# A decoder layer with routed experts: weighting and residual move from the tail into the expert tiles

## What was changed

The share of each pair is worked out on GpSimd per token tile, beside the routing, and written into the table next to the pair's number (8 bytes for each pair in place of 4). The expert stage turns both out of the table. ScalarE's copy of an answer out of PSUM multiplies by the share. A new VectorE instruction adds the gathered row itself where the pair is its token's first. So the gathered rows are kept until that addition; there are five buffers for them in place of three, and three for answers in place of four. GpSimd's program stores the answers of tile i-4 after the gather of tile i. The tail no longer loads own rows and adds the two answers of a token in one instruction.

```diff
-        self.pair_no = tile("pair_no", [P, TOP, TOKEN_TILES])
+        self.pairs = tile("pairs", [P, TOP, TOKEN_TILES, 2])
+        self.pair_no, self.share = self.pairs[:, :, :, 0], self.pairs[:, :, :, 1]
...
-        self.tokens_of = tile("tokens_of", [P, P])
+        self.tokens_of = tile("tokens_of", [P, P, 2])
         self.behind = tile("behind", [P, TOKEN_TILES])
-        self.ratio = tile("ratio", [P, TOKEN_TILES])
-        self.total = tile("total", [P, TOKEN_TILES])
+        self.ratio = tile("ratio", [P, 1])
+        self.total = tile("total", [P, 1])
         self.tokens_in = ctx.enter_context(nc.semaphore("routing_tokens_in"))
...
+            def shares(n):
+                done = SHARE_STEPS * n
+                pool.wait_ge(r.behind_ready, n + 1)
+                pool.tensor_tensor(r.ratio[:, :], r.euler[:, 0:1], r.behind[:, n:n + 1], ALU.pow).then_inc(share_steps, 1)
+                pool.wait_ge(share_steps, done + 1)
+                pool.tensor_scalar(r.total[:, :], r.ratio[:, :], 1.0, None, ALU.add).then_inc(share_steps, 1)
+                pool.wait_ge(share_steps, done + 2)
+                pool.tensor_tensor(r.share[:, 0, n:n + 1], r.total[:, :], consts.neg_one[:, 0:1],
+                                   ALU.pow).then_inc(share_steps, 1)
+                pool.wait_ge(share_steps, done + 3)
+                pool.tensor_tensor(r.share[:, 1, n:n + 1], r.share[:, 0, n:n + 1], r.ratio[:, :],
+                                   ALU.mult).then_inc(share_steps, 1)
+
             def scatter(n):
                 pool.wait_ge(slot_ready, n + 1)
+                pool.wait_ge(share_steps, SHARE_STEPS * (n + 1))
                 for k in range(TOP):
                     pool.indirect_dma_start(
                         out=holders, out_offset=bass.IndirectOffsetOnAxis(ap=r.slot[:, n, k:k + 1], axis=0),
-                        in_=r.pair_no[:, k, n:n + 1], in_offset=None).then_inc(scattered, 16)
+                        in_=r.pairs[:, k, n, :], in_offset=None).then_inc(scattered, 16)
 
             for n in range(TILES):
                 if n > 2:
                     scatter(n - 3)
                 invert(n)
+                if n > 0:
+                    shares(n - 1)
             scatter(TILES - 3)
             scatter(TILES - 2)
+            shares(TILES - 1)
             scatter(TILES - 1)
             pool.wait_ge(scattered, 16 * TOP * TILES)
             pool.wait_ge(plan_steps, 14)
             pool.indirect_dma_start(
-                out=r.tokens_of[0:ROUTED_TILES, :], out_offset=None, in_=holders.rearrange("(b c) o -> b (c o)", c=P),
+                out=r.tokens_of[0:ROUTED_TILES, :, :].rearrange("p c o -> p (c o)"), out_offset=None, in_=holders.rearrange("(b c) o -> b (c o)", c=P),
                 in_offset=bass.IndirectOffsetOnAxis(ap=r.block_of[0:ROUTED_TILES, 0:1], axis=0)
             ).then_inc(r.tokens_in, 16)
...
-    X_BUFS = 3
+    X_BUFS = 5
...
-    A_BUFS = 4
+    A_BUFS = 3
...
-            def load_res(n):
+            def load_picked(n):
                 k = n % (2 * GROUP)
-                if n >= 2 * GROUP:
-                    sp.wait_ge(added, n - 2 * GROUP + 1)
-                sp.dma_start(res[:, k, :], x[n * P:(n + 1) * P, :]).then_inc(res_in[k], 16)
-                if n >= 2 * GROUP:
-                    sp.wait_ge(summed, n - 2 * GROUP + 1)
+                wait(sp, summed, n - 2 * GROUP + 1)
                 sp.dma_start(picked[:, k, :, :], by_token[n * P:(n + 1) * P, :, :]).then_inc(picked_in[k], 16)
 
             weights.load_gate_up(sp, range(1))
...
             for i in range(ROUTED_TILES):
                 if i >= X_BUFS:
-                    pool.wait_ge(x_full, i - X_BUFS + 1)
+                    pool.wait_ge(answer_ready, i - X_BUFS + 1)
                 pool.indirect_dma_start(
                     out=x_raw[:, i % X_BUFS, :], out_offset=None, in_=x,
                     in_offset=bass.IndirectOffsetOnAxis(ap=token_at[:, i:i + 1], axis=0)
                 ).then_inc(x_in[i % X_BUFS], 16)
-                if i > X_BUFS:
-                    keep(i - X_BUFS - 1)
-            for i in range(ROUTED_TILES - X_BUFS - 1, ROUTED_TILES):
+                if i >= X_BUFS - 1:
+                    keep(i - X_BUFS + 1)
+            for i in range(ROUTED_TILES - X_BUFS + 1, ROUTED_TILES):
                 keep(i)
...
-            r = routing
-            pool.wait_ge(r.behind_ready, TOKEN_TILES)
-            pool.tensor_tensor(r.ratio[:, :], r.euler[:, :], r.behind[:, :], ALU.pow).then_inc(share_steps, 1)
-            pool.wait_ge(share_steps, 1)
-            pool.tensor_scalar(r.total[:, :], r.ratio[:, :], 1.0, None, ALU.add).then_inc(share_steps, 1)
-            pool.wait_ge(share_steps, 2)
-            pool.tensor_tensor(r.share[:, :, 0], r.total[:, :],
-                               consts.neg_one[:, 0:1].to_broadcast([P, TOKEN_TILES]), ALU.pow).then_inc(share_steps, 1)
-            pool.wait_ge(share_steps, 3)
-            pool.tensor_tensor(r.share[:, :, 1], r.share[:, :, 0], r.ratio[:, :], ALU.mult).then_inc(share_steps, 1)
...
-            pe.transpose(plan[:, 0:ROUTED_TILES], routing.tokens_of[0:ROUTED_TILES, :],
-                         consts.ident[0:ROUTED_TILES, 0:ROUTED_TILES])
+            for part, to in ((0, 0), (1, P // 2)):
+                pe.transpose(plan[:, to:to + ROUTED_TILES], routing.tokens_of[0:ROUTED_TILES, :, part],
+                             consts.ident[0:ROUTED_TILES, 0:ROUTED_TILES])
...
                 if i >= 2:
-                    pe.wait_ge(answer_ready, i - 1)
+                    pe.wait_ge(scaled_ready, i - 1)
...
-                act.activation(answer[:, i % A_BUFS, :], acc[i % 2][:, :], ACT.Copy).then_inc(answer_ready, 1)
+                if i == 0:
+                    act.wait_ge(share_of_ready, 1)
+                act.activation(answer[:, i % A_BUFS, :], acc[i % 2][:, :], ACT.Copy,
+                               scale=share_of[:, i:i + 1]).then_inc(scaled_ready, 1)
...
+                dve.tensor_copy(share_of[:, :], plan[:, P // 2:P // 2 + ROUTED_TILES]).then_inc(share_of_ready, 1)
+                dve.tensor_scalar(is_first[:, :], plan[:, 0:ROUTED_TILES], float(TOKENS), None,
+                                  ALU.is_lt).then_inc(is_first_ready, 1)
...
+            def add_first(i):
+
+                if i == 0:
+                    dve.wait_ge(is_first_ready, 1)
+                dve.wait_ge(scaled_ready, i + 1)
+                dve.scalar_tensor_tensor(answer[:, i % A_BUFS, :], x_raw[:, i % X_BUFS, :], is_first[:, i:i + 1],
+                                         answer[:, i % A_BUFS, :], ALU.mult, ALU.add).then_inc(answer_ready, 1)
+
             split_x(0)
             for i in range(ROUTED_TILES):
                 if i + 1 < ROUTED_TILES:
...
                 if i > 0:
                     split_hidden(i - 1)
                 hide(i)
+                if i > 1:
+                    add_first(i - 2)
+            add_first(ROUTED_TILES - 2)
             split_hidden(ROUTED_TILES - 1)
-
-            dve.wait_ge(share_steps, 4)
+            add_first(ROUTED_TILES - 1)
 
             def finish(n):
                 g, k = n // GROUP, n % (2 * GROUP)
                 b, at = g % 2, n % GROUP
                 dve.wait_ge(picked_in[k], 16 * (n // (2 * GROUP) + 1))
-                dve.wait_ge(res_in[k], 16 * (n // (2 * GROUP) + 1))
                 if n >= 2 * GROUP:
                     dve.wait_ge(normed_ready, n - 2 * GROUP + 1)
-                dve.scalar_tensor_tensor(y[:, k, :], picked[:, k, 0, :], routing.share[:, n, 0:1], res[:, k, :],
-                                         ALU.mult, ALU.add).then_inc(added, 1)
-                dve.wait_ge(added, n + 1)
-                dve.scalar_tensor_tensor(y[:, k, :], picked[:, k, 1, :], routing.share[:, n, 1:2], y[:, k, :],
-                                         ALU.mult, ALU.add).then_inc(summed, 1)
+                dve.tensor_tensor(y[:, k, :], picked[:, k, 0, :], picked[:, k, 1, :], ALU.add).then_inc(summed, 1)
                 dve.wait_ge(summed, n + 1)
                 if g >= 2:
                     dve.wait_ge(offset_ready, g - 1)
...
```

More of the change, by code:

```diff
@@ L1735, in __init__ @@
         self.hot = tile("hot", [P, TOKEN_TILES, TOP, EXPERTS])
-        self.share = tile("share", [P, TOKEN_TILES, TOP])
         self.slot_f = tile("slot_f", [P, TOKEN_TILES, TOP])
@@ L1813, in output_norm_and_route @@
     norm = NormTile(nc, scope, sem, tag)
-    TABLES = 14
-    nobody = begun[:, :, :].rearrange("p e t -> p (e t)")
+    TABLES = 15
+    share_steps = sem("share_steps")
+    SHARE_STEPS = 4
+    HOLDERS = EXPERTS * TOKENS // P
+    nobody = xT[:, 0:2 * HOLDERS].rearrange("p (c o) -> p c o", o=2)
     cleared = sem("cleared")
@@ L1824, in _ @@
             sp.dma_start(router_raw, w_router).then_inc(router_in, 16)
-            sp.wait_ge(tables_ready, 1)
-            sp.dma_start(holders.rearrange("(p c) o -> p (c o)", p=P), nobody).then_inc(cleared, 16)
```

(26 more changed lines are left out.)

## The computation

```python
def moe_forward(x, w_gate_router, w_gate_proj, w_up_proj, w_down_proj):
    scores = jnp.einsum('bsd,ed->bse', x, w_gate_router)
    topk_scores, topk_idx = jax.lax.top_k(scores, TOP_K)          # TOP_K = 2, 8 experts
    topk_probs = jax.nn.softmax(topk_scores, axis=-1)
    weights = jnp.sum(topk_probs[..., None] * jax.nn.one_hot(topk_idx, E, dtype=x.dtype), axis=-2)
    gate = jnp.einsum('bsd,efd->bsef', x, w_gate_proj)
    up = jnp.einsum('bsd,efd->bsef', x, w_up_proj)
    hidden = jax.nn.silu(gate) * up                               # 192 units per expert
    return jnp.einsum('bsef,edf,bse->bsd', hidden, w_down_proj, weights)
...
x = _layernorm(x + _L0_attn_ref(x, ...), axis=-1)
x = _layernorm(x + _L0_xattn_ref(x, ctx_2048, ...), axis=-1)
x = _layernorm(x + _L0_ffn_ref(x, ...), axis=-1)
```

## Where the time went without the edit

| what | us |
|---|---|
| time, median of 3 runs | 3416.21 (3413.55 to 3417.54) |
| the profiled execution's own time | 3417.52 |
| its span | 3415.8 |
| first turning of rows in the expert stage | 3081.23 |
| GpSimd issues the last store of answers | 3335.35 |
| shares begun on GpSimd, done | 3336.34, 3345.88 |
| first sum of the tail on VectorE | 3345.90 |
| busy TensorE matmul, share of the span | 3158.6, 92% |
| busy VectorE, ScalarE, GpSimd | 53%, 53%, 48% |
| transfers of the tail, 25 each | answers 512 KB, own rows 256 KB, output 256 KB |

### Its profile

How to read it: one execution, slowest core, us unless ns; L and a number is a source line. 1 busy time by engine, 2 the same in 40 slices (tenths; PEclk the granted TensorE clock), 3 DMA queues, 4 the chain that set the end, 5 groups by cost and what they waited for, 6 DMA issues and landing times. The chain is left out here.

```text
span 3415.8 us, 59626 instructions
## 1 busy us (share of the span) xinstructions
PE 3158.6 (92%) x17411; PEld 2680.7 (78%) x17411; DVE 1809.3 (53%) x3349; ACT 1814.3 (53%) x6563; POOL 1635.4 (48%) x1898
## 2 busy tenths in 40 slices
PE   7999999988999999699999999999999899969990
PEld 6888888876788888578888888888888778857880
DVE  4333333325344444367777677776677655553436
ACT  5666666654343434366666666666666522223442
POOL 3555555541222222266677666676666422224442
PEclk9999999988999999899999999999999899989995
DMA  3222222215645454463333333333333255523338
GB/s 120 86 63 63 63 67 67 63 52 198 181 142 162 138 164 137 116 174 80 80 90 83 77 77 82 79 90 82 77 79 83 75 169 129 123 72 112 122 113 313
DMA packets 596663, 371.26 MB, mean 109 GB/s; under 512 B 305033, under 2 KB 549488, under 8 KB 596094
## 3 DMA queue, kind: packets, MB, share of 16 engines
q1 hardware_dynamic: 578494, 325.89, 34.4%
q0 software_dynamic: 10784, 29.95, 2.7%
q10 hardware_dynamic: 7200, 13.11, 1.0%
HBM read 215.95 MB, written 139.79 MB: 104 GB/s over the span
## 5 line engine op out<-in xcount | busy, mean ns | idle before, releaser
L807 POOL TENSOR_TENSOR cross_p<-cross_p,cross_inv_sum 100x722 f32<-100x722 f32 x256 | 356.1, 1391 | 20.0
L665 ACT ACTIVATE cross_p<-cross_p,cross_neg_max 100x361 f32<-100x361 f32 x512 | 300.6, 591 | 58.3 <-DVE cross_neg_max L761 58.3
L53 PE MATMUL cross_work<-cross_w_hi,cross_c_hi 128*128 128x512 f32 (+1 forms) x768 | 316.0, 411 | 16.3 <-POOL cross_c_lo L779 16.3
L804 POOL TENSOR_TENSOR cross_inv_sum<-cross_row_sum,neg_one 100x2 f32<-100x2 f32 x256 | 178.1, 696 | 313.1 <-ACT cross_p L665 313.1
L55 PE MATMUL cross_work<-cross_w_hi,cross_c_lo 128*128 128x512 f32 (+1 forms) x768 | 303.7, 395 | 0.0
L54 PE MATMUL cross_work<-cross_w_lo,cross_c_hi 128*128 128x512 f32 (+1 forms) x768 | 302.7, 394 | 0.0
L769 DVE TENSOR_TENSOR cross_pT_lo<-cross_turn,cross_pT_hi 128x400 fp32r<-128x400 f32 (+1 forms) x384 | 216.1, 570 | 132.1 <-ACT cross_pT_hi L679 122.8
L757 DVE SCALAR_TENSOR_TENSOR cross_p<-cross_scores,cross_q_norms,cross_mask 100x361 f32<-100x361 f32 x512 | 277.8, 584 | 0.1
L1505 ACT ACTIVATE self_out_square<-self_out_q_tok 128x128 f32<-128x128 f32 x400 | 118.9, 298 | 295.7 <-DVE self_out_q_tok L1646 295.7
L679 ACT ACTIVATE cross_pT_hi<-cross_turn 128x400 fp32r<-128x400 f32 (+1 forms) x384 | 188.4, 499 | 141.6 <-PE cross_turn L571 141.5
L53 PE MATMUL self_work<-self_w_hi,self_x_hi 128*128 128x512 f32 x600 | 249.6, 416 | 14.6 <-DVE self_w_lo L1260 14.6
(11 more groups left out here) (259 smaller groups left out, 9838.0 us busy)
## 6 DMA issues: line engine op xcount, KB each, us to landing
heads<-self_o SPq DMA_DIRECT2D x128, 200.0 KB, 2.5
self_out_h_raw<-heads SPq DMA_DIRECT2D x100, 256.0 KB, 4.1
queries_hi<-self_out_qT_hi SPq DMA_DIRECT2D x100, 256.0 KB, 2.3
queries_lo<-self_out_qT_lo SPq DMA_DIRECT2D x100, 256.0 KB, 2.8
cross_q_hi<-queries_hi SPq DMA_DIRECT2D x128, 200.0 KB
cross_q_lo<-queries_lo SPq DMA_DIRECT2D x128, 200.0 KB
heads<-cross_o SPq DMA_DIRECT2D x128, 200.0 KB, 2.6
cross_out_h_raw<-heads SPq DMA_DIRECT2D x100, 256.0 KB, 4.0
```

The lines of the kernel that those rows point to most:

```text
L53: pe.matmul(out, sh, mh, start=first, stop=False)
L665: last = act.activation(p_sb[0:SEQ, g % P_BUFS, h, :], p_sb[0:SEQ, g % P_BUFS, h, :], ACT.Exp, bias=neg_max[0:SEQ, g % P_BUFS, h:h + 1], a ...
L804: pool.tensor_tensor(inv_sum[0:SEQ, g % P_BUFS, here], row_sum[0:SEQ, g % P_BUFS, here], neg_one[0:SEQ, 0:len(heads)], ALU.pow).then_inc(i ...
L807: pool.tensor_tensor(p_sb[0:SEQ, g % P_BUFS, here, :], p_sb[0:SEQ, g % P_BUFS, here, :], inv_sum[0:SEQ, g % P_BUFS, here].unsqueeze(2).to_ ...
```

## Forecast, written ahead of the run

The prediction took the ring of row buffers to set the expert loop's pace, in place of nearly always busy TensorE, and bytes the tail's, in place of VectorE: 3416 + 45 - 24 + 1 = 3438 us, range 3406 to 3460 us.

## On the chip

The kernel needs nearly the same time, 0.28% more.

The changed kernel takes 3425.62 us (median of 8 runs, 3422.47 to 3429.1) beside 3415.64 us of the kernel before in the same comparison (8 runs, 3412.95 to 3417.54). The ratio is 1.0028, with a 95% interval of 1.0018 to 1.0037: slower by 10 us.

What follows compares the result with a forecast made beforehand.

Steps and rivals of the forecast that it cites:

- The ring's term: Expert loop: with five buffers, gathered rows land 1.7 us late per two tiles, adding about 45 us over 52 tiles.
- the way to the other side: Expert loop: 3.3 us to landing already contains the issue; ring costs some 20 us, end 3408 us; chance of faster 0.18.
- The tail's term: Tail after the loop: bytes need 48 us, about 53 us with both ends where it is 77; 24 us saved.
- VectorE's extra pass is nearly free: Expert loop: VectorE's own extra pass, some 0.75 us, fits into its idle time.
- Shares beside the routing and the second turning of the plan, +1 us: Shares worked out beside the scatters, and a second turning of the plan: together they add about 1 us.

## Afterwards

### Why the prediction got the direction and not the size

**The main cause.** The kernel got slower, by 10 us, because the buffer of gathered rows is now released by the addition of the own row, and no longer by the turning. With five buffers, addition, store issue, gather, landing, turning, products and the addition two tiles on form a ring of 9.48 us, where two tiles need 8.66 us. The loop, from the turning of the second of its 57 tiles to ScalarE's start on the last answer, went from 250.4 to 274.8 us, and the tail behind it gave 20.0 us back. With six buffers for rows and two for answers in place of five and three, and nothing else changed, the loop took 252.2 us and the kernel 3401.3 us, 0.9952 of the kernel before; with four buffers for rows it took 3778 us (one run). With only the gather issued ahead of the store it took 3407.6 us, and with only the addition moved to the start of VectorE's step 3406.5 us.

**Which side.** The prediction said slower, by 22 us (3438 us), from a longer loop against a shorter tail. It came out slower by 10 us, at 3425.6 us. The mechanism and the side were right, and the size was more than twice too large. The ring was put 20.6 us too high, the tail's gain 4 us too high, and 2.1 us on the way into the tail were left out; the two smaller errors make up for part of the large one. The stretches are read from the two profiled executions, which differ by 6.0 us where the medians differ by 10.

**The ring's term, the step that failed.** The prediction worked out how late the gathered rows land, 1.7 us for every two tiles, and made 45 us of it over 52 tiles. It measured 24.4 us. The prediction took the issue of the gather, 0.97 us, and then 3.3 us to landing. The timeline after shows the rows turned 3.37 us after the *start* of the gather's instruction: the landing time already contains the issue. The trace of the kernel before had shown it too, at the start of the expert stage. The chain of waits there has a gather that began at 3077.65 us and released a turning at 3081.23 us, 3.58 us later, with its issue of 0.96 us inside:

```profile
3077.65 3.53 DMA experts_x_raw<-x,experts_token_at
3081.23 1.12 PE experts_turn L2348 x4
```

The predicted ring was two tiles of 4.33 us and 1.6 to 1.7 us more, some 10.3 us; without the 0.97 us counted twice it is some 9.4 us, against 9.48 measured. The measured ring is 0.41 us late per tile, 21 us over 52 tiles, and so explains most of the loop's 24.4 us. The prediction had named exactly this as the way to the other side and gave it the smaller chance; the time that it gave for that case, 3408 us, did not come, as it also needed a better tail than was measured. The Trainium skill, "DMA: Bandwidth & Descriptors", in the section on the anatomy of one DMA on the GpSimd path, fits a transfer as 2.0 us and its bytes at 436 GB/s, which makes an estimate of 2.6 us for 256 KB. The stores here landed 2.7 us and the gathers 3.3 us after their start, so the trace agrees with it for the stores, and the gathers took 0.7 us more than the estimate.

**The tail's term.** The prediction let the bytes set the tail's pace, 48 us, with 5 us for its two ends: -24 us. It measured -20.0 us (77.5 to 57.5 us). The first load took 4.0 us to land, and the last group's way out, from the end of VectorE's last statistics near 3413.4 to the end at 3421.8, takes 8.4 us. Both ends together were allowed some 5 us. Before, the way out was just as long (3407.4 to 3415.8), so this could have been read off. That the bytes and no longer VectorE would set the tail was right in part: VectorE's pass fell to 680 ns and it waited 14.7 us for landings.

**VectorE's extra pass is nearly free.** That was right: in the run with six buffers each tile has the same 746 ns pass and the loop is 1.8 us above the old one.

**Shares beside the routing and the second turning of the plan, +1 us.** This can't be checked. The second turning of rows came 0.5 us earlier than before, but in the profiled executions of the changed kernel and its four variants, which have the same program up to there, it came anywhere from 3077.2 to 3083.1 us.

**Not foreseen: the way into the tail, +2.1 us.** The last addition stands behind the last scaled copy, and each of the last stores waits until the one before it has landed. The last three began at 3352.15, 3355.61 and 3361.52 us.

### What to carry to other kernels

When a buffer's release moves to a later reader, write down the ring from that release to the next one over the same buffer, in-order queues included, and divide by the tiles that it spans: here 9.48 us over two tiles against 4.33 us a tile. If it loses by little, an exchange of two issues or one more buffer, taken from where there is slack, repairs it: 3407.6 and 3401.3 us here, in place of 3425.6. If it spans only one tile, each tile takes a whole turn of the ring: 3778 us here. Before adding two durations from a profile, find in one example where the second of them begins.

### What the runs showed of the hardware

- In these traces an indirect transfer's time to landing, as the profile gives it (3.3 us for 256 KB gathered, 2.7 us for stores), runs from the start of GpSimd's instruction of 0.96 us, and not from its end.
- Waits of up to 1.2 us before each tile left TensorE's granted clock at 1.00 in the loop (3100 to 3200 us). With four buffers for rows, waits of 5 to 6 us before each tile brought it to 0.73 on average, with stretches at the level of 1.2 GHz. There the kernel took 103 us more than a ring of 9.5 us per tile would have made it, and TensorE's part of the ring took 5.39 us in place of 3.00. The Trainium skill, "TensorE: Matmul & The Clock Gate", Part 1, says that the gate halves the clock of an array that has sat idle. The run with four buffers agrees, with four turning products of 1.11 us in place of 0.66.
- GpSimd's last store began 3.2 us after the landing it waited for (3358.30 to 3361.52), with nothing in the profile that accounts for it. In the kernel before, too, GpSimd was idle for 5.02 us ahead of its last store, and the profile names no releaser.
